# More rows fetched one by one through byte offsets, masks loaded in pairs, and a node update normalized on VectorE

**Profile.** One profiled execution on the slowest core, in us unless ns is written; L12 is line 12 of the kernel. 1 busy time (PEld: TensorE's weight loads), 2 busy tenths in 40 slices (PEclk: granted clock), 3 DMA queues, 4 the chain that ended last, 5 costly groups with the idle time before them and its releaser, 6 DMA issues. The chain is left out here.

```text
span 2244.2 us, 55506 instructions
## 1 busy us (share of the span) xinstructions
PE 1650.3 (74%) x9003; PEld 1223.4 (55%) x9003; DVE 1627.5 (73%) x7012; ACT 571.2 (25%) x1705; POOL 1601.7 (71%) x1726
## 2 busy tenths in 40 slices
PE   6788777777777787777876776667666776666676
PEld 5455455544545554554546666556665666656652
DVE  6567666666766666666757888777887878878777
ACT  5222222222222222222642222222222222222213
POOL 4777777777777777775657777777777777777732
PEclk9999999999999999999878889998999989999987
DMA  6333333333333333332134444444444444444431
GB/s 212 97 98 98 97 97 97 93 101 98 93 97 98 97 97 97 97 97 76 43 90 119 125 127 122 129 122 127 126 122 126 121 128 125 123 126 126 125 87 63
DMA packets 157805, 243.50 MB, mean 109 GB/s; under 512 B 55407, under 2 KB 102793, under 8 KB 157449
## 3 DMA queue, kind: packets, MB, share of 16 engines
q0 software_dynamic: 77280, 158.78, 26.4%
q1 hardware_dynamic: 72532, 78.25, 11.4%
q10 hardware_dynamic: 7637, 2.94, 0.6%
HBM read 226.50 MB, written 13.26 MB: 107 GB/s over the span
## 5 line engine op out<-in xcount | busy, mean ns | idle before, releaser
L677 POOL DMA_INDIRECT rows<-table,indices x805 | 761.1, 946 | 259.5 <-issue 246.0
L628 POOL DMA_INDIRECT rows<-table,indices x805 | 761.3, 946 | 255.3 <-issue 255.0
L809 ACT ACTIVATE ends<-ps,is_end 128x96 f32<-128x96 f32 x832 | 215.6, 342 | 789.8 <-PE ps L1027 600.0
L1297 DVE TENSOR_TENSOR_SCAN scanned<-stream,ps 96x512 f32<-96x512 f32 x208 | 252.4, 1213 | 161.5 <-PE ps L1019 156.3
L1191 DVE TENSOR_SCALAR onehot<-ps,dst_rel,gate 128x128 f32<-128x128 f32 x832 | 338.0, 407 | 43.2 <-DVE gate L1181 36.8
L1007 PE MATMUL ps<-onehot,ends 128*96 128x128 f32 x1664 | 255.7, 302 | 112.5 <-ACT ends L809 100.3
L1276 DVE TENSOR_SCALAR onehot<-ps,dst_rel 128x128 f32<-128x128 f32 x832 | 283.4, 341 | 53.5 <-PE ps L1035 48.1
L897 PE MATMUL ps<-w_edge,stream 128*128 128x384 f32 x832 | 308.0, 493 | 2.4 <-ACT edge_work L751 2.4
L915 PE MATMUL ps<-rows,ident 128*128 128x384 f32 x416 | 188.1, 534 | 159.0 <-DMA rows<-table,indices 158.6
L1007 PEld LDWEIGHTS ps<-onehot,ends 128*96 128x96 f32 x1664 | 216.6, 182 | 145.7 <-ACT ends L809 132.1
L1019 PE MATMUL ps<-ident,rows 128*96 128x128 f32 x806 | 147.9, 312 | 183.6 <-DMA rows<-table,indices 181.9
(11 more groups left out here) (125 smaller groups left out, 1538.7 us busy)
## 6 DMA issues: line engine op xcount, KB each, us to landing
stream<-same_dst SPq DMA_DIRECT2D x208, 192.0 KB
direct_rows<-table ACTq DMA_DIRECT2D x1800, 0.8 KB
direct_rows<-table ACTq DMA_DIRECT2D x1800, 0.8 KB
rows<-table,indices POOLq DMA_INDIRECT x1610
direct_rows<-table SPq DMA_DIRECT2D x1410, 0.8 KB
direct_rows<-table SPq DMA_DIRECT2D x1410, 0.8 KB
stream<-in_edge_attr_t SPq DMA_DIRECT2D x52, 256.0 KB
table<-rows SPq DMA_DIRECT2D x13, 386.0 KB, 3.2
```

The lines of the kernel that those rows point to most:

```text
L628: nc.gpsimd.indirect_dma_start(rows[:, slot, j * ROW0:(j + 1) * ROW0], None, table0[:, :], bass.IndirectOffsetOnAxis(ap=indices[:, at % (4 ...
L677: nc.gpsimd.indirect_dma_start(rows[:, slot, j * ROW1:(j + 1) * ROW1], None, table1[:, :], bass.IndirectOffsetOnAxis(ap=indices[:, at % (4 ...
L1297: nc.vector.tensor_tensor_scan(scanned[:, slot % 2, :], stream[0:D, slot, :], ps[0:D, slot % 2, :], 0.0, ALU.mult, ALU.max).then_inc(scan_ ...
```

**Old kernel.**

| what | before |
|---|---|
| median of 3 runs | 2245.09 us (2243.76 to 2249.26) |
| the profiled execution's own time | 2246.22 us |
| its span | 2244.2 us |
| GpSimd busy | 1601.7 us, 71% |
| VectorE busy | 1627.5 us, 73% |
| TensorE matmuls busy | 1650.3 us, 74% |
| ScalarE busy | 571.2 us, 25% |
| rows fetched singly, both stages together | 3600 issued by ScalarE, 2820 by SyncE |

**Reference program.**

```python
h = relu(layernorm(x))
z = concat(h[src], edge_attr)                       # layer 0, per edge
m = gelu(z @ mW1 + mb1) @ mW2 + mb2
g = sigmoid(gelu(z @ gW1 + gb1) @ gW2 + gb2)
agg = segment_sum(m * g, dst)
u = h + gelu(concat(h, agg) @ uW1 + ub1) @ uW2 + ub2
x = x + layernorm(u) * ln_g + ln_b
h = relu(layernorm(x))                              # layer 1
mean = segment_sum(h[src], dst) / max(degree, 1)
hp = relu(h @ W_pool + b_pool)
top = segment_max(hp[src], dst)
o = batchnorm(h @ W_self1 + mean @ W_neigh1) + batchnorm(h @ W_self2 + top @ W_neigh2)
x = x + leaky_relu(o)
```

**Modification.** Thirty-three groups instead of 25 have a direct tile, SyncE and ScalarE fetch 63 and 65 of its rows instead of 56 and 72. GpSimd multiplies the node numbers of all direct tiles by the row size once at the start, and the registers are loaded with these byte offsets; tables and row buffers are addressed as bytes. Masks are loaded for two groups at once. In the update the first normalization and its scale, three passes on three engines before (ScalarE, GpSimd, VectorE's addition), become two sets of four VectorE passes; the copy of the turned rows goes from VectorE to ScalarE; and the pipeline has four lags instead of five.

```diff
-N_DIRECT = 25
-DIRECT = [(NG - 4) * (n + 1) // N_DIRECT for n in range(N_DIRECT)]
+N_DIRECT = 33
+DIRECT = [LEAD + (NG - 4 - LEAD) * (n + 1) // N_DIRECT for n in range(N_DIRECT)]
-SP_ROWS, ACT_ROWS, PER_LOAD, EARLY = 56, 72, 24, 3
+SP_ROWS, ACT_ROWS, PER_LOAD, EARLY = 63, 65, 24, 3
...
+        direct_bytes = direct_rows[:, :, :].bitcast(mybir.dt.uint8)
+        table_bytes = [t[:, :].rearrange("(a n) f -> a (n f)", a=1).bitcast(mybir.dt.uint8) for t in (table0, table1)]
...
-                engine.dma_start(direct_rows[to:to + 1, n % 2, 0:width],
-                                 table[bass.ds(nodes[kind][i % PER_LOAD], 1), :]).then_inc(landing[n % 2], 16)
+                engine.dma_start(direct_bytes[to:to + 1, n % 2, 0:width],
+                                 table_bytes[phase][0:1, bass.ds(nodes[kind][i % PER_LOAD], width)])\
+                      .then_inc(landing[n % 2], 16)
...
-                sp.dma_start(direct_src[0:1, n % 3, :], src_direct[n:n + 1, :]).then_inc(direct_loaded[phase][n % 3], 16)
+                sp.dma_start(direct_src[0:1, n % 3, :], direct_offsets[n:n + 1, phase, :]).then_inc(direct_loaded[phase][n % 3], 16)
...
-            def load_mask(at):
-                wait(sp, scan_done, at - RING + 1)
-                sp.dma_start(stream[0:D, at % RING, :],
-                             same_dst[at * CHUNK:(at + 1) * CHUNK].partition_broadcast(D))\
-                  .then_inc(mask_loaded[at % RING], 16)
+            def load_masks(pair):
+                wait(sp, scan_done, 2 * pair + 2 - RING)
+                half = pair % 2
+                sp.dma_start(stream[0:D, 2 * half:2 * half + 2, :].rearrange("p a b -> p (a b)"),
+                             same_dst[2 * pair * CHUNK:2 * (pair + 1) * CHUNK].partition_broadcast(D))\
+                  .then_inc(mask_loaded[half], 16)
...
+            for phase, width in enumerate((ROW0, ROW1)):
+                nc.gpsimd.tensor_scalar(direct_offsets[:, phase, :], direct_nodes[:, :], 4 * width, None, ALU.mult)\
+                  .then_inc(offsets_made, 1)
...
-                    nc.gpsimd.tensor_tensor(y, y, scale_ln[:, :].unsqueeze(1).to_broadcast([P, 4, D]), ALU.mult)\
-                      .then_inc(update_scaled, 1)
...
-                    for j in range(4):
-                        last = nc.scalar.activation(y_tile[:, slot % 2, j, :], h_tile[:, slot % 2, j, :], ACT.Identity,
-                                                    bias=nmr[:, slot % 2, j:j + 1], scale=rstd[:, slot % 2, j:j + 1])
-                    last.then_inc(update_normalized, 1)
...
+                    nc.scalar.activation(h_feat[0:D, bass.ds(at * CHUNK, CHUNK)], ps[0:D, 4 + slot % 2, :], ACT.Copy)\
+                      .then_inc(update_copied, 1)
...
-                    nc.vector.tensor_tensor(chunk, chunk, y_tile[:, slot % 2, :, :], ALU.add)\
-                      .then_inc(update_x_added, 1)
+                    for j in range(4):
+                        last = nc.vector.scalar_tensor_tensor(
+                            out=node_tile(x_nodes, at, j), in0=y_tile[:, slot % 2, j, :],
+                            scalar=rstd[:, slot % 2, j:j + 1], in1=node_tile(x_nodes, at, j), op0=ALU.mult, op1=ALU.add)
+                    last.then_inc(update_x_added, 1)
...
-                    minus_mean_rstd(mv, rstd, nmr, slot % 2, update_nmr)
...
-                    nc.vector.tensor_copy(h_feat[0:D, bass.ds(at * CHUNK, CHUNK)], ps[0:D, 4 + slot % 2, :])\
-                      .then_inc(update_copied, 1)
...
+                    for j in range(4):
+                        last = nc.vector.scalar_tensor_tensor(
+                            out=y_tile[:, slot % 2, j, :], in0=h_tile[:, slot % 2, j, :],
+                            scalar=mv[:, slot % 2, j, 0:1], in1=scale_ln[:, :], op0=ALU.subtract, op1=ALU.mult)
+                    last.then_inc(update_centered, 1)
...
-            walk(dve, NCH, 5, RING, 2 * RING, update)
+            walk(dve, NCH, 4, RING, 2 * RING, update)
```

More of the change, by code:

```diff
@@ L166, in gnn @@
         direct_src = sb("direct_src", [1, 3, P], I32)
+        direct_nodes = sb("direct_nodes", [N_DIRECT, P], I32)
+        direct_offsets = sb("direct_offsets", [N_DIRECT, 2, P], I32)
+        direct_bytes = direct_rows[:, :, :].bitcast(mybir.dt.uint8)
+        table_bytes = [t[:, :].rearrange("(a n) f -> a (n f)", a=1).bitcast(mybir.dt.uint8) for t in (table0, table1)]
         tail_src = sb("tail_src", [1, TAIL_ROWS], I32)
@@ L281, in gnn @@
         tail_loaded = sem("tail_loaded")
+        nodes_loaded = sem("nodes_loaded")
+        offsets_made = sem("offsets_made")
         tail_rows = sems("tail_rows", 2)
@@ L305, in gnn @@
         update_rstd = sem("update_rstd")
-        update_scaled = sem("update_scaled")
+        update_centered = sem("update_centered")
         update_x_added = sem("update_x_added")
@@ L311, in gnn @@
         update_rstd2 = sem("update_rstd2")
-        update_nmr = sem("update_nmr")
-        update_normalized = sem("update_normalized")
         update_nmr2 = sem("update_nmr2")
@@ L323, in gnn @@
         self_kept = sem("self_kept")
-        mask_loaded = sems("mask_loaded", RING)
+        mask_loaded = sems("mask_loaded", 2)
         index1_loaded = sems("index1_loaded", RING)
@@ L376, in fetch_direct @@
             n, k, steps = work
-            table, width = ((table0, ROW0), (table1, ROW1))[phase]
+            width = 4 * (ROW0, ROW1)[phase]
             low, high = share(rows, k, steps)
@@ L391, in fetch_direct @@
                     nodes[kind] = nc.values_load_multi_w_load_instructions(
-                        direct_src[0:1, n % 3, first + i:first + i + count], engines=[kind], min_val=0, max_val=N - 1,
-                        skip_runtime_bounds_check_because="sources are node numbers")[1]
+                        direct_src[0:1, n % 3, first + i:first + i + count], engines=[kind], min_val=0,
+                        max_val=(N - 1) * width, skip_runtime_bounds_check_because="sources are node numbers")[1]
                 to = first + i
-                engine.dma_start(direct_rows[to:to + 1, n % 2, 0:width],
-                                 table[bass.ds(nodes[kind][i % PER_LOAD], 1), :]).then_inc(landing[n % 2], 16)
+                engine.dma_start(direct_bytes[to:to + 1, n % 2, 0:width],
+                                 table_bytes[phase][0:1, bass.ds(nodes[kind][i % PER_LOAD], width)])\
+                      .then_inc(landing[n % 2], 16)
         nodes = {}
@@ L422, in _ @@
             load_x(1)
+            sp.dma_start(direct_nodes[:, :], src_direct).then_inc(nodes_loaded, 16)
             sp.wait_ge(edge_weights_zero, 1)
@@ L455, in _ @@
             sp.dma_start(tail_src[:, :], src_tail).then_inc(tail_loaded, 16)
+            sp.wait_ge(offsets_made, 2)
             for n in range(2):
@@ L529, in _ @@
                 load_sources(n, 1)
-            for at in range(RING):
-                load_mask(at)
+            for pair in range(2):
+                load_masks(pair)
             sp.wait_ge(ones_made, GROUP)
             def store1(step):
-                if (c := step.item(5)):
+                if (c := step.item(4)):
                     at, slot, turn = c
@@ L540, in store1 @@
                       .then_inc(update_stored[slot], 16)
-            walk(sp, NCH, 5, RING, 2 * RING, store1)
+            walk(sp, NCH, 4, RING, 2 * RING, store1)
             for slot in range(RING):
@@ L555, in load1 @@
                     load_sources(work[0] + 2, 1)
-                if at >= RING:
-                    load_mask(at)
+                if at >= RING and at % 2 == 0:
+                    load_masks(at // 2)
                 fetch_direct(sp, mybir.EngineType.SP, step, 1, SP_ROWS, 0, sp_rows[1])
@@ L601, in _ @@
             pool.wait_ge(columns_made, 2)
+            pool.wait_ge(nodes_loaded, 16)
+            for phase, width in enumerate((ROW0, ROW1)):
+                nc.gpsimd.tensor_scalar(direct_offsets[:, phase, :], direct_nodes[:, :], 4 * width, None, ALU.mult)\
+                  .then_inc(offsets_made, 1)
             def prepare(step):
@@ L635, in update @@
             def update(step):
-                if (c := step.item(3)):
+                if (c := step.item(2)):
                     at, slot, turn = c
@@ L661, in update @@
                     wait(pool, update_eps, at + 1)
-                    wait(pool, update_normalized, at - 1)
+                    wait(pool, update_x_added, at - 1)
                     nc.gpsimd.tensor_tensor(rstd[:, slot % 2, :], var_eps[:, :], power[:, :], ALU.pow)\
                       .then_inc(update_rstd, 1)
-            walk(pool, NCH, 5, RING, 2 * RING, update)
+            walk(pool, NCH, 4, RING, 2 * RING, update)
             for slot in range(RING):
@@ L771, in update @@
                 if (c := step.item(4)):
+                    at, slot, turn = c
+                    wait(act, update_turned, at + 1)
```

(32 more changed lines are left out.)

**Outcome.** The kernel now needs 30.2% more time.

The change makes the kernel slower by almost a third: 2922.45 us (2920.42 to 2925.14, 4 runs) against 2244.43 us of the kernel before measured beside it, a ratio of 1.302 with a 95% interval of 1.3001 to 1.3039. The time lies far outside the range of 2211 to 2243 us.

What follows compares the result with a forecast made beforehand. GpSimd's gathers were taken to bound both edge stages, some 2012 of 2245 us; eight fewer per stage save 2 x 8 x 1.25 = 20 us, the update nothing net, giving 2226 us, range 2211 to 2243.

Steps and rivals of the forecast that it cites:

- a reload at its old price: Edge stages, ScalarE: each direct tile needs three reloads of row registers at about 2 us, 6 us in all.
- a row at 0.30 us: Edge stages, ScalarE: issuing one row transfer falls from 0.38 to 0.30 us because the offset needs no multiplication.
- The strongest way to slower: First edge stage: issue price does not fall, 33 tiles cost 30 us instead of saving 10, about 2265 us; slower 0.12.
- It should just fit: Edge stages, ScalarE: rows, reloads and rest, 34 us at worst at old prices, fit into 29 us per direct tile.
- the 10 us that eight gathers are worth in a stage: Edge stages, GpSimd: eight gathers fewer per stage at 1.25 us each, 20 us saved over both stages.
- the rest: Edge stages, ScalarE: remaining work of about half a microsecond in each of 6.1 steps, 3 us per direct tile.
- the loading of masks in pairs: Edge stages, SyncE: loading masks for two groups at once relieves SyncE; no size of its own given.
- nothing net: Update, VectorE: 0.2 to 0.6 us more a chunk, 3 to 8 us in 13, against about 5 us from one lag less.

**Why the prediction was wrong.**

**The main cause.** The change moved the border between the two engines' rows from 56 to 63, and with it the start of ScalarE's register loads off a 16-byte boundary. From there a load took about 0.2 us for every single register: 24 registers 5.3 us instead of 1.67. The loads stand in ScalarE's program among the Tanh and Gelu of the first edge stage and the copies of the second, so what waits for these, in the end the ring of gathered rows, waited for the loads too: VectorE's waits for the Gelu went from 137 to 364 us, TensorE's for the copies from 100 to 453 us, and with the column named next they are back at 143 and 82. With one empty column that puts ScalarE's offsets back on such a boundary, and nothing else altered, the changed kernel took 2265.05 us instead of 2922.45. The 657 us given back are close to the 640 us by which the sum of ScalarE's 198 loads fell, from 964 to 325 us. The kernel before, with one row moved from ScalarE to SyncE (57 and 71) and none of the rest, took 2742.24 us, in one run, with loads of 5.3 us.

**The step that failed: a reload at its old price.** The prediction took three reloads of the row registers for each direct tile at about 2 us, read from 2.27 us of idle time in the trace of the kernel before, where the load itself took 1.67, and asked only whether the rows fit. It treated the price as a property of the instruction. It hangs on the address, which the new split altered; the diff shows that in one line, and the prediction passed over it. The three loads measured 5.33, 5.31 and 3.94 us, 14.6 us a tile where 6 were put. With 65 rows at 0.31 us and the 4.5 us of everything else that the repaired kernel shows below, that is 39 us a tile, and 6.1 steps of 1348.5 / 208 us, which the first edge stage took, are 39.5.

**The rows became cheaper, as estimated.** The prediction put a row at 0.30 us once no multiplication stands ahead of it. Eight transfers in 2.42 us after the change are (2.42 - 0.22) / 7 = 0.31 us apart, against 0.38. The strongest way to slower that it named, a price that does not fall, is not what happened. That it gave about 2265 us for this, and the kernel with the empty column took 2265.05, is chance: that kernel loses its time in the update and the second edge stage, not 30 us in the first.

**"It should just fit" was wrong as well, by a little.** The prediction let ScalarE's rows, reloads and remaining work fit into the time between two direct tiles. With the loads repaired by the empty column its 65 rows and three reloads need about 65 x 0.31 + 1.67 + 1.67 + 1.54 = 25 us, and with the rest of its work they did not fit into the 29 us between direct tiles: the first stage took 1006.3 us, as long as before with eight gathers more. With five rows handed to SyncE (68 and 60) it took 995.7 us. So the 10 us that eight gathers are worth in a stage are right where the issuing engines keep up. Mis-sized was the rest, put at half a microsecond in each of 6.1 steps: a step of the repaired first stage took 1006.3 / 208 = 4.84 us, so 29.5 us a tile, of which the 25 leave 4.5 us or 0.74 us a step. Waits are part of that, for VectorE's logits ahead of the Tanh (70.9 us in a stretch of 850) and for TensorE ahead of the Gelu (67.9 us); which of them makes the difference was not tried. Some 2 us less for each tile, five rows and a shorter last load, were enough to make it fit.

**In the second stage none of the splits tried gained anything.** The prediction let the loading of masks in pairs relieve SyncE and took 10 us there too. With ScalarE's loads on a 16-byte boundary the second stage took 1016.6 us with 63 and 65, 1020.5 with 68 and 60, 1043.2 with 56 and 72, all above the 1006.8 of before. With many rows SyncE issues without a pause and its masks come late; with few, ScalarE has no slack. Loading masks one at a time left it at 1017.2 us, so the pairs as such are not the cause. Whether fewer direct tiles in this stage would gain was not tried.

**The update is not "nothing net".** By the prediction it was to cost 0.2 to 0.6 us a chunk and win back a step of lag. VectorE's period went from 4.80 to 6.00 us: four passes take 1.01 us, not the 0.74 of the row that had lent the price, and VectorE waits 0.63 us in each chunk for GpSimd's reciprocal root, which the passes ahead of it do not cover. Net of what the shorter pipeline gives back, the gap between the last gather of one stage and the first of the next grew from 103.4 to 112.3 us in the repaired kernel: 9 us lost.

The repaired kernel's 19.6 us over the span of before is then 9 for the update, 10 for the second stage, 0.7 for the first, and next to nothing at both ends.

**The clock** of TensorE, granted at a mean of 0.927 of full speed before and 0.792 after, went with the slow loads: the empty column touches no matrix product, and with it the mean is 0.909. How much of the 2922.45 us the lower clock adds by itself was not separated.

**What to carry to other kernels.**

When a list of values is loaded into registers in parts, look at the byte at which each part begins, not only at the counts: keep it on a multiple of 16, with a padding column if the split calls for it. A change of a split, a count or an offset that looks like bookkeeping can alter the price of an instruction that stays the same in the source, so ask of each row of the old trace that carries a sum what its duration depends on. And before work is moved off a saturated engine, add up the issue, reload and waiting time of the engines that take it over; busy shares leave all of it out.

**What the runs showed of the hardware.**

On ScalarE and SyncE the register loads come out as about 0.4 us and 0.2 us for each read, if a read brings four registers from a 16-byte boundary and one otherwise, and registers left over from the fours come singly. That rule is worked out from the medians of the loads of a stage in the runs above:

| registers | start | engine | reads by the rule | by the rule, us | measured, us |
|---|---|---|---|---|---|
| 24 | 16-byte boundary | ScalarE | 6 | 1.6 | 1.66 to 1.79 |
| 17 | 16-byte boundary | ScalarE | 4 + 1 | 1.4 | 1.54 |
| 12 | 16-byte boundary | ScalarE | 3 | 1.0 | 1.07 |
| 8 | 16-byte boundary | SyncE | 2 | 0.8 | 0.78 |
| 15 | 16-byte boundary | SyncE | 3 + 3 | 1.6 | 1.65 |
| 24 | off a 16-byte boundary | ScalarE | 24 | 5.2 | 5.29 to 5.44 |
| 17 | off a 16-byte boundary | ScalarE | 17 | 3.8 | 3.94 |

The count matters too: 15 registers cost SyncE as much as 24 (1.59 to 1.69 us); by the rule the last three come singly. SyncE's loads of 14 and of 20 registers, five reads each by the rule, took 1.44 and 1.46 us. The constants are not those of VectorE: its loads of four destinations, each from a 16-byte boundary, take 0.34 us in the kernel before, where the rule would give 0.6. Off a boundary only ScalarE's loads were seen.

```profile
L1158 DVEq TENSOR_LOAD <-dst_i x624: 337/342/598, 72.2 to 2170.5; - x156
```

The Trainium skill, "Runtime: NRT & Kernel Launch", section "Instruction fetch mechanics", puts a TENSOR_LOAD, the instruction of these loads out of SBUF, at about 200 ns a register, in bulk too. The traces agree off the boundary, where 24 and 17 registers are 1.4 us apart, 0.2 us each; from a 16-byte boundary the measurement is 0.07 us a register for 24 of them, and it decides.
